# Row transfers queued behind the operands of the third tail product, and absolute sums moved to ScalarE

## The diff under test

The four row transfers and the wait ahead of them move from before the load of LA[6:8] to behind the two loads of RES. VectorE's scaling of the rows moves from before the row sums to behind the addition into E1. VectorE's chunks of W_fc's absolute sums go from 0, 8, 10, 12, 14 to 0, 10, 14, and ScalarE goes through chunks up to 9, instead of 7, before the first block's rows.

```diff
-K_V = (0, 8, 10, 12, 14)
-K_ABS = 8
+K_V = (0, 10, 14)
+K_ABS = 10
...
                 keep(n)
-                if b + 1 < NB:
-                    sync.wait_ge(d_hs, D0 + 16 * (8 * w + 8))
-                    for m in range(4):
-                        rows_in(m)
                 sync.wait_ge(d_sp, D0 + 16 * (n + 1))
                 sync.dma_start(out=flat(LA[:, 6:8]), in_=kept(1, 6, 8)).then_inc(d_rb, 16)
                 sync.wait_ge(p_t5, w + 1)
                 load_weights(w, 2)
                 sync.dma_start(out=flat(RES6[:]), in_=kept(3, 0, 6)).then_inc(d_rs, 16)
                 sync.dma_start(out=flat(RES2[:]), in_=kept(3, 6, 8)).then_inc(d_rc, 16)
+                if b + 1 < NB:
+                    sync.wait_ge(d_hs, D0 + 16 * (8 * w + 8))
+                    for m in range(4):
+                        rows_in(m)
                 sync.wait_ge(p_fr, n + 1)
                 sync.dma_start(out=flat(FRL[:, 0:8]), in_=kept(2, 0, 8)).then_inc(d_r7, 16)
...
                 vector.tensor_tensor(out=both(E4), in0=ZB, in1=both(E1), op=OP.add).then_inc(v_e4, 1)
-                if b + 1 < NB:
-                    rows_apply(b + 1)
                 vector.wait_ge(d_sq2, 16 * n)
                 vector.tensor_tensor(out=S2W[:, 0, :], in0=S2W[:, 0, :], in1=S2W[:, 1, :], op=OP.add)
                 rows_of_sums(GTQ, S1B, S2W[:, 0, :])
                 vector.wait_ge(p_t4, w + 1)
                 vector.tensor_tensor(out=both(E1), in0=WB, in1=both(E1), op=OP.add).then_inc(v_e5, 1)
+                if b + 1 < NB:
+                    rows_apply(b + 1)
                 stats(b)
```

## What the kernel has to compute

```python
x = x + attn(layernorm(x), w_qkv, w_o)     # softmax over an axis of length 1: attention is all ones,
                                           # so attn adds one row per sequence
h = einsum('btd,hd->bth', layernorm(x), ternary(W_fc))     # 1024 -> 4096
h = layernorm(gelu(h), ln_w, ln_b)
x = x + einsum('bth,dh->btd', h, ternary(W_proj))          # 4096 -> 1024
# ternary(W) = sign(W/g) * min(round(|W/g|), 1),  g = mean(|W|) + 1e-6
```

## Baseline

| | |
|---|---|
| time, median of 3 (lowest to highest) | 1841.38 us (1838.49 to 1841.45) |
| profiled execution: its time, its span | 1840.31 us, 1838.8 us (core 3) |
| spans of the 8 cores | 1824.9 to 1838.8 us |
| TensorE busy | 1754.2 us (95%) |
| VectorE busy | 1346.5 us (73%) |
| ScalarE busy | 752.4 us (41%) |
| TensorE idle before the PB<-QP,RES products, released by DMA RES<-kept | 13.7 us |
| VectorE, one pass over 4 rows of XR at the boundary 5 to 6 | 4.63 us |

### Its profile

The page is one execution under the profiler, slowest core; times in us unless marked ns, Lnnn a source line. Parts: engine busy times, 40 slices in busy tenths (PEclk is TensorE's granted clock), DMA queues, the critical chain, the costliest instruction groups (busy, mean ns, idle before and its releaser), DMA issues.

```text
span 1838.8 us, 28183 instructions; the slowest of 8 cores (1824.9 to 1838.8 us)
## 1 busy us (share of the span) xinstructions
PE 1754.2 (95%) x9930; PEld 976.3 (53%) x9930; DVE 1346.5 (73%) x1940; ACT 752.4 (41%) x995; POOL 104.7 (6%) x162
## 2 busy tenths in 40 slices
PE   6289999999999999999999999899998999999999
PEld 3244444444444444444444777458763777458754
DVE  6788856667678776649999588488857888477755
ACT  0378852133124331013222477127751577127740
POOL 0000000000000000000000011011100111011001
PEclk9579999999999999999999999999999999999999
DMA  9945585400444005700222386947787486936585
GB/s 294 335 173 183 184 270 182 143 1 1 121 154 137 1 1 164 260 35 1 91 71 75 116 218 165 276 166 183 193 209 262 130 219 158 295 133 169 153 235 200
DMA packets 108987, 292.38 MB, mean 159 GB/s; under 512 B 9008, under 2 KB 43952, under 8 KB 101680
## 3 DMA queue, kind: packets, MB, share of 16 engines
q1 hardware_dynamic: 90064, 223.99, 38.0%
q0 software_dynamic: 18784, 66.59, 14.4%
HBM read 185.70 MB, written 71.30 MB: 140 GB/s over the span
## 4 chain that ended last, share of the span: by engine, by line
PE 73%; DMA 9%; DVE 6%; DVEq 5%; issue 3%; ACT 3%; SPq 1%; POOL 0%; ACTq 0%; POOLq 0%
PE FB L1009 22%; PE PB L1194 16%; PE PB L1114 9%; PE PB L1177 5%; PE FB L1163 4%; DMA RES<-kept 3%; PE FB L975 3%; PE FB L1177 3%; PE PB L960 3%; PE PB L1030 3%; DMA WF<-wf 2%; PE FB L904 2%; PE PB L1070 2%; PE FB L1030 1%; DMA kept<-FR 1%
## 5 line engine op out<-in xcount | busy, mean ns | idle before, releaser
L1009 PE MATMUL FB<-LT,QF 128*128 128x512 f16 x2048 | 447.6, 379 | 0.1
L1009 PEld LDWEIGHTS FB<-LT,QF 128*128 128x128 fp8e4 x2048 | 200.3, 98 | 241.7 <-issue 0.5
L1194 PE MATMUL PB<-LTW,QF 128*128 128x256 f16 x2048 | 238.6, 273 | 3.6 <-DVE C2b L1915 3.6
L1114 PE MATMUL PB<-QP,G 128*128 128x512 fp8e4 x1024 | 223.7, 381 | 2.2 <-DVE XE L1452 2.2
L718 ACT ACTIVATE GTQ<-FB 128x512 f32<-128x512 f32 x128 | 76.0, 594 | 362.0 <-PE FB L1009 233.8
L1194 PEld LDWEIGHTS PB<-LTW,QF 128*128 128x128 fp8e4 x2048 | 200.2, 98 | 34.6 <-issue 5.7
L1194 PE MATMUL PB<-LTW,QS 128*128 128x256 f16 x1536 | 182.1, 273 | 0.0
L1114 PEld LDWEIGHTS PB<-QP,G 128*128 128x128 f16 x1024 | 100.5, 98 | 124.1 <-issue 5.2
L1194 PEld LDWEIGHTS PB<-LTW,QS 128*128 128x128 fp8e4 x1536 | 150.0, 98 | 28.1 <-issue 0.3
L1888 DVE TENSOR_TENSOR FR<-FS,FR 128x1024 f16<-128x1024 f32 x96 | 117.4, 1222 | 21.1 <-ACT FR L778 18.0
L1177 PE MATMUL PB<-QP,RES 128*128 128x512 fp8e4 x512 | 117.3, 390 | 13.7 <-DMA RES<-kept 13.7
(11 more groups left out here) (295 smaller groups left out, 2313.5 us busy)
## 6 DMA issues: line engine op xcount, KB each, us to landing
XR<-wp SPq DMA_DIRECT2D x64, 512.0 KB, 5.3
kept<-FR SPq DMA_DIRECT2D x32, 1024.0 KB, 4.8
QP<-qsums SPq DMA_DIRECT2D x21, 1024.0 KB, 8.4
XR<-x SPq DMA_DIRECT2D x36, 512.0 KB, 5.2
WF<-wf SPq DMA_DIRECT2D x15, 1024.0 KB, 31.7
blocks<-TR SPq DMA_DIRECT2D x16, 512.0 KB, 3.0
XR<-blocks SPq DMA_DIRECT2D x64, 128.0 KB, 3.4
S2W<-GTQ POOLq DMA_DIRECT2D x16, 512.0 KB, 4.6
```

The source lines that it names most:

```text
L1009: last = tensor.matmul(out=F[j % 4], lhsT=QF[:, j, 128 * d:128 * d + 128], rhs=LT[:, s, d, :], start=(d == 0 and s == 0), stop=(d == 7 and ...
L1114: last = tensor.matmul(out=P[tg % 2][:, 512 * hh:512 * hh + 512], lhsT=G[:, j, s, 128 * tg:128 * tg + 128], rhs=QP[:, j, 512 * hh:512 * hh ...
L1194: last = tensor.matmul(out=bank[:, 256 * h:256 * h + 256], lhsT=left(k, 2 * s + h, c), rhs=LTW[RIGHT[k]][:, t, c, :], start=opens and h == ...
```

## Measured

Change in run time: +0.43%.

| | before | after |
|---|---|---|
| median time | 1841.38 us | 1848.09 us |
| ratio to before | | 1.0043, 95% interval 1.0028 to 1.0058 |
| spans of the 8 cores | 1824.9 to 1838.8 us | 1837.2 to 1846.4 us |
| TensorE waits before PB<-QP,RES | 13.7 us | 0.0 us |
| TensorE waits before FB<-QP,FRL, for QP<-qsums | 0.0 us | 15.8 us |

A forecast was written before the change was run, and what follows sets the result against it. It took TensorE's waits for RES at three boundaries as the cost, with VectorE's chain to the C2a sum limiting the gain: 4.8 us from the boundaries plus 0.2 us from the start, 5 us, gives 1836.4 us; range 1827 to 1844 us.

The forecast's parts named there:

- RES will be there when TensorE is: Boundary of blocks 5 and 6, before the third tail product: the 4.44 us wait goes; that product ends 4.4 us earlier.
- Not all of that reaches the next block, since VectorE has only 0.3 us of slack at the C2a sum: Tail into next block: of about 5 us gained, VectorE's chain to the C2a sum lets only part through.
- The rows land when RES did, 24.6 us behind the mark, and the third product is read 1.6 us earlier: Tail: rows land about 1391.6 us instead of 1382.3, third product read about 1406.2; three boundaries give about 4.8 us.
- The start gains 0.2 us: Start: VectorE drops two chunk sums of 2.2 us each, but filler matmuls last until 116.93 us; 0.2 us counted.
- the loss that was named as possible: Start: the two early chunks delay ScalarE's square root, so the gain of about 0.5 us is lost again.
- The way to the other side: Tail: rows land at 1396 us or later, VectorE reads 3 us later per boundary, 1850 us; chance of slower 0.14.

## Afterwards

### Why the prediction was wrong

It forecast 1836.4 us, 5 us faster; the measured time was 1848.09 us, 0.43% slower. Times "behind the mark" count from the small product at L1263, right behind the first product of the tail; medians are over eight cores and three boundaries.

The main cause: in the tail the DMA engines are full (a share of 1.03 over 26.6 us), and one queue carries RES, the rows, FRL and the weights. Putting the 2 MB of rows behind RES removed one wait and left two later limits. First, the rows came 13.5 us later (27.3 instead of 13.8 us behind the mark, where their scaling starts), which made VectorE's read of the third product, and with it its sum into C2a that the next block's first step waits for, 2.6 and 2.5 us later. Second, TensorE came earlier to the fourth product of the tail, the one with FRL, but its weights landed at 38.2 us behind the mark (36.8 before): the product started only 0.7 us earlier, the 13.7 us in which TensorE waited for RES became 15.8 us of waiting for these weights, and at the lower clock behind the wait TensorE lost 1.7 us more, so that it began the next block 1.1 us later than before.

Four kernels show the two limits. The changed kernel has a ratio of 1.0043 to the kernel before; with VectorE's scaling of the rows left out 1.0028; with the load of those weights cut from 1 MB to 64 KB 1.0039; with both 0.9973. In the 1.0028 one run of ten, 1863.09 us, weighs much; by plain means without it the ratio is 1.0017, and the order of the four stays.

- "RES will be there when TensorE is": right. The wait went from 13.7 to 0.0 us.
- "Not all of that reaches the next block, since VectorE has only 0.3 us of slack at the C2a sum": right in mechanism. In the changed kernel TensorE waits 5.6 us in all for the C2a sum on the slowest core. With the weights' load cut to 64 KB, TensorE began the next block 5.5 us earlier than in the changed kernel (62.3 us behind the mark instead of 67.8), and the kernel was no faster.
- "The rows land when RES did, 24.6 us behind the mark, and the third product is read 1.6 us earlier": this is the first step that failed. The rows took the place of RES in the queue but not its landing time: the scaling started at 27.3 us, and behind it came about what had been counted, 9.3 us of scaling, 2 us of statistics and 3 us of bases: the read came at 42.0 us instead of the forecast 39.2. And the 40.8 us of before, from which the gain was taken, were those of one boundary of the slowest core; the median of all 24 was 39.4. So the read came 2.6 us later than before, and not 1.6 us earlier: of the error of 4.2 us at each of three boundaries, 2.8 us are the landing time and 1.4 us the boundary that was taken for typical.
- Not in the sum at all, and the second step that failed: the wait for the weights of the product with FRL. The forecast let TensorE run on after the third product, whose end came earlier indeed (at 33.3 instead of 40.5 us behind the mark, boundary of blocks 5 and 6 on the slowest cores). That load is issued only when the second product of the tail has ended (19.3 us behind the mark in both kernels) and landed at 38.2 us, so 0.7 us of the gain was left, and the lower clock behind the wait cost more than that (29.3 us from there to the next block instead of 27.6). This eats the gain even with VectorE out of the way: without the scaling the next block still started at 68.0 us behind the mark (66.7 before), and the kernel was still slower than before, 1.0028, the new split of the absolute sums included.
- "The start gains 0.2 us": right for the sum, wrong for the whole. The filler matmuls hid most of VectorE's earlier sum, as forecast (ready at 111.2 us, used at 115.0; the wait of 0.57 us for it is gone). But the loss that was named as possible came: the square root started 0.7 to 4.4 us behind its operand on the cores of the changed kernel (0.3 us before), and the new split alone made the kernel 0.14% slower (0.05 to 0.23%), 2.6 us.
- The way to the other side, with rows so late that VectorE reads the third product 3 us later and 1850 us, was named and given a chance of 0.14 for slower; it had VectorE's half of the mechanism, and not the weights.

What is left open: how the loss divides between the tail and the start is known only by the difference of two ratios (0.43% and 0.14%), each with an interval of its own, as the tail's half was not run alone with both its parts. In the profile of the changed kernel the first matmul with QF of block 0 starts at 116.8 us, as before the change (116.9, medians of eight cores), so the start's part may be smaller there.

### What to carry to other kernels

Where the DMA engines are full for the whole of a stretch, reordering a queue is a trade: list every load that the stretch needs, with the time at which each is needed, and price the ones that now come last. Look for the second limit under the first before counting a gain; two cuts, worth 0.04 and 0.15% alone, were worth 0.7% together here (1.0043 to 0.9973). Ask also whether a load can move at all: one whose issue waits for an earlier product stays where it is when the loads ahead of it change places. Work given to an idle engine is free only if nothing that others wait for stands behind it in that engine's order: ScalarE was idle because its data had not landed, and two more chunks made the small square root behind them wait for data too.

### What the runs showed of the hardware

- In one queue the loads landed in the order of issue. At the boundary of blocks 5 and 6 of the changed kernel, core 2, RES landed 14.2 and 16.2 us behind the tail's mark, the four row transfers 18.8 to 26.5, the first part of FRL 32.4, the weights 37.6 and the second part of FRL 40.7. The rows' scaling could start only 20.9 us after the first of their issues (1377.49 to 1398.35) although 2 MB at the 250 GB/s of the stretch is 8 us; the rest is what stood ahead of them or ran beside them. The Trainium skill, "DMA: Bandwidth & Descriptors", section "Queues, rings and completion order", says that each DMA engine takes one queue's descriptors in ring order and goes round robin between queues. The first half agrees with RES ahead of the rows; GpSimd's loads of XEH, issued at 1391.57 on the other queue, are a candidate for the second, which no run here isolates.
- Cutting 960 KB (0.98 MB) from each of three weight loads brought the product behind them forward by 3.7 us (from 38.4 to 34.7 us behind the tail's mark), which is 266 GB/s; with the scaling left out as well it was 3.1 us (38.6 to 35.5), 317 GB/s. The stretches of these traces with the DMA engines full moved 235 to 380 GB/s, so a load there cost about its bytes at such a rate.
- TensorE's granted clock was 1.00 up to the waits for RES and for the weights and had a mean of 0.81 in the 9 us behind the one (32 matmuls of 128x512 in 8.63 us; 7.07 us where no wait stood ahead) and 0.75 from 1.5 to 6.5 us behind the end of the other.
